# Signalling a pair's probabilities by token half, and transposing in that order

**Trace summary.** One profiled execution on the slowest core, in us unless ns is written; L12 is line 12 of the kernel. 1 busy time (PEld: TensorE's weight loads), 2 busy tenths in 40 slices (PEclk: granted clock), 3 DMA queues, 4 the chain that ended last, 5 costly groups with the idle time before them and its releaser, 6 DMA issues.

```text
span 1163.3 us, 19522 instructions
## 1 busy us (share of the span) xinstructions
PE 1112.9 (96%) x7105; PEld 780.5 (67%) x7105; DVE 838.6 (72%) x1972; ACT 650.5 (56%) x1554; POOL 343.1 (29%) x443
## 2 busy tenths in 40 slices
PE   4799999999999999999999999999998899999997
PEld 3467767776767676767767776767675566666665
DVE  5988788878886899689788878886888224333343
ACT  5865785768386748765785768486735212121210
POOL 0431452246135505531452245145405000000000
PEclk9899999999999999999999999999999899999999
DMA  8211100100010002001100100010030000000000
GB/s 283 62 38 31 30 1 10 41 10 2 10 41 11 1 11 50 2 1 33 28 1 11 41 10 1 10 32 1 1 136 15 1 0 1 19 1 19 1 19 19
DMA packets 14649, 30.05 MB, mean 26 GB/s; under 512 B 4762, under 2 KB 8346, under 8 KB 12954
## 3 DMA queue, kind: packets, MB, share of 16 engines
q1 hardware_dynamic: 14554, 28.80, 8.3%
HBM read 25.03 MB, written 3.77 MB: 25 GB/s over the span
## 4 chain that ended last, share of the span: by engine, by line
PE 86%; issue 5%; DVE 5%; POOL 2%; ACT 2%; DMA 0%; SPq 0%; POOLq 0%; DVEq 0%
PE psO L534 10%; PE psO L367 10%; PE psO L518 10%; PE psT L500 8%; PE psS L726 8%; PE psO L751 7%; PE psS L622 5%; PE psS L439 5%; PE psO L527 4%; PE psS L469 3%; PE psT L367 3%; PE psT L469 2%; PE psS L458 2%; POOL ee L1510 2%; PE psS L443 2%
## 5 line engine op out<-in xcount | busy, mean ns | idle before, releaser
L1510 POOL TENSOR_TENSOR ee<-ee,rec 128x512 f32<-128x512 f32 (+1 forms) x256 | 236.3, 933 | 180.5 <-DVE rec L1007 180.5
L1462 ACT ACTIVATE g<-psS,inb 128x512 f32<-128x512 f32 x64 | 43.8, 687 | 168.4 <-DVE g L1173 151.2
L500 PEld LDWEIGHTS psT<-ident,ee 128*128 128x128 f32 x896 | 102.4, 141 | 52.0 <-POOL ee L1510 25.9
L500 PE MATMUL psT<-ident,ee 128*128 128x128 f32 x896 | 120.8, 275 | 15.9 <-POOL ee L1510 8.1
L1321 ACT ACTIVATE ee<-psS,sbias,q_r 128x130 f32<-128x130 f32 (+1 forms) x256 | 128.0, 513 | 14.2 <-DVE sbias L900 14.0
L518 PE MATMUL psO<-pt,v 128*64 128x256 f32 (+1 forms) x1024 | 125.1, 365 | 0.0
L912 DVE COPY pt<-psT 128x512 f32<-128x512 f32 (+1 forms) x128 | 78.7, 614 | 57.2 <-PE psT L500 55.6
L726 PE MATMUL psS<-g,w_a 128*128 128x512 f32 x256 | 116.9, 600 | 0.8 <-ACT g L1452 0.8
L751 PE MATMUL psO<-w_b,g 128*128 128x256 f32 x512 | 115.6, 379 | 0.0
L1003 DVE CUSTOM_DVE_ANT_0 ee<-ee,g 128x256 f32<-128x256 f32 x256 | 106.1, 469 | 6.0 <-ACT ee L1364 6.0
L751 PEld LDWEIGHTS psO<-w_b,g 128*128 128x128 f32 x512 | 97.3, 190 | 16.1
(11 more groups left out here) (179 smaller groups left out, 2143.5 us busy)
## 6 DMA issues: line engine op xcount, KB each, us to landing
w_b<-lr_d SPq DMA_DIRECT2D x24, 192.0 KB
inb<-in_x SPq DMA_DIRECT2D x8, 256.0 KB, 2.7
inb<-in_x_t SPq DMA_DIRECT2D x8, 256.0 KB, 3.0
inb<-in_box_i SPq DMA_DIRECT2D x8, 256.0 KB, 3.6
inb<-in_ctx_t SPq DMA_DIRECT2D x8, 256.0 KB, 2.9
w_a<-in_w_in SPq DMA_DIRECT2D x1, 2048.0 KB, 8.6
w_b<-in_w SPq DMA_DIRECT2D x1, 2048.0 KB, 8.7
out<-g SPq DMA_DIRECT2D x16, 128.0 KB, 1.8
```

What stands on the lines that cost most here:

```text
L500: mm = nc.tensor.transpose(psT[:, hh, lo:lo + P], src, ident[:, :])
L1510: return nc.gpsimd.tensor_tensor(dst, ee[:, i % 3, t, :, lo:lo + n], rec[:, i, 2 * t:2 * t + 2].unsqueeze(2).broadcast_to([P, 2, n]), ALU. ...
```

**Old kernel.**

| | before |
|---|---|
| median of 3 runs | 1165.17 us (1163.72 to 1165.64) |
| profiled execution, its own time | 1165.13 us |
| span in the profile | 1163.3 us |
| TensorE matmul (PE) busy | 1112.9 us, 96% |
| TensorE weight load (PEld) busy | 780.5 us, 67% |
| VectorE (DVE) busy | 838.6 us, 72% |
| ScalarE (ACT) busy | 650.5 us, 56% |
| GpSimd (POOL) busy | 343.1 us, 29% |
| mean granted TensorE clock | 0.991 of full speed |

**Task.**

```python
# first attention: x (8, 256, 256), 16 heads of 64, 2 null keys ahead of 256 keys
sim = jnp.einsum('bhid,bjd->bhij', q, k) * SCALE
sim = jnp.where(causal_mask, neg, sim)
attn = jax.nn.softmax(sim, axis=-1)
out = jnp.einsum('bhij,bjd->bhid', attn, v)
...
# cross attention: g (8, 16, 256, 256) from the boxes
a = jnp.einsum('bhqd,bhkd->bhqk', q, k) / jnp.sqrt(jnp.float32(D_K))
mn = jax.nn.softmax(jnp.log(jnp.clip(g, 1e-06, None)) + a, axis=-1)
out = jnp.einsum('bhqk,bhkd->bqhd', mn, v).reshape(b, nq, H * D_V)
```

**Patch.** GpSimd signals `s_pn` after each token half (two counts for a pair, NT = 2). TensorE's waits count accordingly: the transposes of a pair wait for its first count, go through the blocks of the first token half for both heads, wait for the second count, and go through the blocks of the second half. Before, the order was head by head with both halves inside, after one wait. Every block is written to the same place as before, and `s_tr` is still signalled once, after the last block.

```diff
--- before.py
+++ after.py
@@ -481,7 +481,7 @@
 
                 def transposes(p, first):
                     i = first + p
-                    pe.wait_ge(s_pn, b * NPAIR + i + 1)
+                    pe.wait_ge(s_pn, NT * (b * NPAIR + i) + 1)
                     if i == 0:
                         pe.wait_ge(s_ring_a, taken(b, XK[1]))
                     if i == CH:
@@ -490,14 +490,14 @@
                     if i >= 1:
                         pe.wait_ge(s_pta, b * NPAIR + i)
                         pe.wait_ge(s_ptv, b * NPAIR + i)
-                    for hh in range(2):
-                        if first == 0:
-                            places = ((0, 0, 0), (1, 0, P), (1, 1, 2 * P))
-                        else:
-                            places = ((0, 0, 0), (1, 0, P), (0, 1, 2 * P), (1, 1, 3 * P))
-                        for t, j, lo in places:
-                            src = ee[:, i % 3, t, hh, NULLS + j * P:NULLS + (j + 1) * P]
-                            mm = nc.tensor.transpose(psT[:, hh, lo:lo + P], src, ident[:, :])
+                    for t in range(NT):
+                        if t == 1:
+                            pe.wait_ge(s_pn, NT * (b * NPAIR + i) + 2)
+                        for hh in range(2):
+                            for j in range(t + 1 if first == 0 else NT):
+                                lo = (t + 2 * j) * P if j == 0 or first else 2 * P
+                                src = ee[:, i % 3, t, hh, NULLS + j * P:NULLS + (j + 1) * P]
+                                mm = nc.tensor.transpose(psT[:, hh, lo:lo + P], src, ident[:, :])
                     mm.then_inc(s_tr, 1)
 
                 def values(p, first):
@@ -572,7 +572,7 @@
                     if s >= 3:
                         values(s - 3, 0)
 
-                pe.wait_ge(s_pn, b * NPAIR + CH)
+                pe.wait_ge(s_pn, NT * (b * NPAIR + CH))
                 o = use(b, PNT)
                 for t in range(NT):
                     mm = nc.tensor.transpose(o[:, t * P:(t + 1) * P], pn[:, t, :], ident[:, :])
@@ -1515,8 +1515,7 @@
                     for t in range(NT):
                         share(pn[:, t, 2 * NULLS * p:2 * NULLS * (p + 1)].rearrange("p (h n) -> p h n", h=2), p, t, 0, NULLS)
                         n = (t + 1) * P
-                        step = share(ee[:, p % 3, t, :, NULLS:NULLS + n], p, t, NULLS, n)
-                    step.then_inc(s_pn, 1)
+                        share(ee[:, p % 3, t, :, NULLS:NULLS + n], p, t, NULLS, n).then_inc(s_pn, 1)
                 pool.wait_ge(s_var, variances(b, LN1_VAR))
                 inverse_root(ln_r[:, :], ln_v[:, :]).then_inc(s_rstd, 1)
                 if not last:
@@ -1524,8 +1523,7 @@
                 for i in range(CH, NPAIR):
                     pool.wait_ge(s_rec, b * NPAIR + i + 1)
                     for t in range(NT):
-                        step = share(ee[:, i % 3, t, :, NULLS:NULLS + S], i, t, NULLS, S)
-                    step.then_inc(s_pn, 1)
+                        share(ee[:, i % 3, t, :, NULLS:NULLS + S], i, t, NULLS, S).then_inc(s_pn, 1)
                     if not last and i == CH + 3:
                         key_power(b)
                 if not last:
```

**Forecast.** The prediction took TensorE, busy 96% of the span, to set the time. From 1165.2 us it took 4.5 for shortened waits and added 1.3 for met waits: 1162.0 us, range 1158.0 to 1168.0.

**Outcome.** Run time stayed within half a per cent, down by 0.45%.

The changed kernel takes 1159.82 us (median of 6 runs, 1159.0 to 1161.15), the kernel before, beside it, 1165.75 us (6 runs). The ratio is 0.9955, 95% interval 0.9945 to 0.9965: 5.9 us faster, where 3.2 us were forecast. The profiled execution took 1161.15 us.

What follows compares the result with a forecast made beforehand.

Steps and rivals of the forecast that it cites:

- The size of one piece: Second cross attention pair: four of eight transposes, 0.11 us each, move into TensorE's idle time, ending about 0.44 us earlier.
- The step from twelve waits to twelve gains: TensorE's 12 waits for GpSimd ahead of the transposes, 8.1 us: about 12 x 0.44 = 5.3 us gained, counted as 4.5.
- waits in the first attention: There only two of six transposes belong to the first half, so some waits give no more than half of 0.44 us.
- That the gain stays: Scores after the second pair's transposes can start earlier, and with them VectorE and ScalarE, so the gain was expected to stay.
- The cost of a met wait: One added wait in the middle of each of 128 pairs, between short transposes: 0.01 us each, 1.3 us in all.
- The sum: Whole kernel: 1165.2 us less 4.5 gained plus 1.3 for added waits, about 1162.0 us.

**Why the prediction held in its range, and which steps of it failed.**

The main cause of the gain (5.9 us by the times, 4.3 us by the traces) is that the transposes of the first token half moved into time in which TensorE had been waiting for GpSimd's second half. With the order of the blocks and the signals of the change but no early start the kernel took 1165.73 us against 1165.4 us before. With the early start in only 20 of the 128 pairs, all in cross attention, it took 1160.69 us against 1165.31 us.

- **The size of one piece was right.** The forecast was four transposes of 0.11 us each, 0.44 us. A batch element, taken from the first transposes of one cross attention to those of the next, became 0.43 us shorter, 108.93 to 108.50 us.
- **The step from twelve waits to twelve gains was wrong.** The forecast multiplied 0.44 us by all 12 waits that the profile put down to GpSimd, and took off some for waits in the first attention. None of the 12 is there: seven are at the second cross attention pair of the first seven elements, five in cross attention of the last. With the early start at the second pair alone an element stayed at 108.92 us, because the third pair, whose probabilities GpSimd finished at a time that does not depend on the second, then waited 0.33 us. Only with both pairs early did an element take 108.48 us. So it took 14 pairs to cash in seven waits; in the last element six early pairs gave 1.3 us, three pieces of 0.43 us and not five. The traces sum to 7 x 0.43 + 1.3 = 4.3 us, ten pieces, where 5.3 us were multiplied out and 4.5 us counted. That 4.5 came near 4.3 is luck: it is twelve pieces less a discount for waits that are not there.
- **That the gain stays was right, but not for the reason given.** The forecast had VectorE and ScalarE follow TensorE's scores behind the second pair's transposes. Those are the fifth pair's scores, and what the third pair waits for was issued ahead of them: with the second pair alone early, the third pair's transposes could not start sooner. What let the gain stay was that the third pair started early too.
- **The cost of a met wait was too high.** The forecast allowed 0.01 us for each of 128 pairs, 1.3 us. A block of eight transposes with its signals long there took 0.87 us with the wait in the middle and 0.87 us without it, and the kernel with 20 early pairs, so with 108 such waits fewer, was not faster than the changed kernel (1160.69 and 1159.82 us; 108.48 and 108.50 us for an element, which has 14 such waits fewer).
- **The sum** was 3.2 us, of 4.5 less 1.3; the traces show 4.3 us, the times 5.9 us, with an interval of 4.1 to 6.4 us that holds the traces' figure. About 1.6 us lie outside what the batch elements show, and no experiment was made for them. The recorded clocks point to the mix of runs: three of the six runs of the changed kernel had a mean granted clock of 0.994 and took 1159.0 to 1159.3 us, the other three 0.991 to 0.992 and 1160.3 to 1161.2 us. Of the 40 runs of the kernel before that were timed beside the experiments, only one had 0.994, and the 19 at 0.991 to 0.992 have a median of 1164.73 us. That is 4.2 us above the 1160.51 us of the changed kernel's three, as the traces have it. Why the changed kernel's runs had the higher clock more often, and whether it is chance, was not shown.

The hidden gate at the third pair could have been read before the change: in the trace of the kernel before, the third pair's transposes began at 229.10 us, 0.05 us after GpSimd's end, as the second pair's did, and the list of waits had nothing there because the matmuls before them are drawn to 228.55 + 0.66 = 229.21 us. The Trainium skill's page "Perfetto Trace Analysis" (section "Tensor Engine Instruction (MATMUL, LD_WEIGHTS)") says that the profiler estimates TensorE's end times from the size of the instruction and a memory delay. This trace agrees: the transposes start 0.11 us before the drawn end of the matmuls ahead of them.

**What to carry to other kernels.**

Handing over halves pays as much of the consumer's work as fits into its wait, here 0.43 us a time, and only where that wait sets the end. Before multiplying one gap by its count, look at the next hand-over of the same kind: if the producer finished there just before the consumer began, it is a second gate behind the first, whether or not idle time is marked, and both must open. A signal and a met wait more cost nothing visible here even between transposes of 0.11 us, so the split needs no choosing of pairs.

**What the runs showed of the hardware.**

GpSimd's two operations of a pair took 2.04 us with one signal and 2.04 us with a signal after each. The Trainium skill's page "GPSIMD Engine Reference" (section "2.1 Instruction dispatch") says that an instruction's completion gates what waits on its semaphore and does not hold back the next one; this trace agrees.

With the early start in 118 pairs (all but the second cross attention pair of each element and the fourth and sixth of the last), TensorE waited 1.85, 1.82 and 1.94 us for GpSimd at the second, fourth and sixth pair of the last element, where the kernel before waited 1.50, 1.37 and 1.37 us. In that execution the granted clock was 0.66 in 885 to 890 us and again in 895 to 900 us, so part of each stretch was at 1.2 instead of 2.4 GHz, and eight transposes took 1.63 instead of 1.09 us. The clock stayed at 1.00 there in the kernel before. The end of the last element came out 3.2 us longer (71.50 against 68.32 us). One profile shows this; of that kernel's 12 timed runs five had a mean granted clock of 0.988, and none of the 40 runs of the kernel before was under 0.989. Nothing was tried to tell whether the longer waits brought it about.
